# A decoder layer with routed experts: expert rows added into the output by the scatter, instead of stored, reloaded and summed

**Profile.** The page is one execution under the profiler, slowest core; times in us unless marked ns, Lnnn a source line. Parts: engine busy times, 40 slices in busy tenths (PEclk is TensorE's granted clock), DMA queues, the critical chain, the costliest instruction groups (busy, mean ns, idle before and its releaser), DMA issues.

```text
span 319.4 us, 5043 instructions
## 1 busy us (share of the span) xinstructions
PE 269.2 (84%) x1480; PEld 174.5 (55%) x1481; DVE 159.4 (50%) x466; ACT 133.5 (42%) x472; POOL 95.8 (30%) x114
## 2 busy tenths in 40 slices
PE   2997698879797977999989999889878798789952
PEld 1564344445454543667666866667655565557741
DVE  2643526575757463632586388443332334234246
ACT  2345827686868676683053642112122121212210
POOL 3200101212121100001164004457666666664500
PEclk9999969999999999999999999999999989999995
DMA  7999872000000100000001200133222222331166
GB/s 229 271 323 370 258 194 79 2 0 3 0 1 2 51 26 2 0 3 0 3 0 67 68 0 0 27 91 99 82 82 79 86 77 87 82 95 52 66 181 232
DMA packets 20157, 26.89 MB, mean 84 GB/s; under 512 B 2656, under 2 KB 17386, under 8 KB 20138
## 3 DMA queue, kind: packets, MB, share of 16 engines
q1 hardware_dynamic: 15115, 16.98, 17.8%
q0 software_dynamic: 2976, 8.13, 8.7%
q10 hardware_dynamic: 2047, 1.54, 1.5%
HBM read 20.48 MB, written 6.16 MB: 83 GB/s over the span
## 4 chain that ended last, share of the span: by engine, by line
PE 54%; ACT 15%; another core or an unknown queue 9%; DVE 8%; issue 6%; DMA 4%; POOL 2%; SPq 1%; ACTq 0%; DVEq 0%; POOLq 0%
ACT pr_s L943 9%; PE bank L822 7%; PE bank L511 6%; PE bank L479 5%; PE bank L829 5%; PE bank L523 3%; PE bank L504 3%; PE bank L814 2%; PE bank L600 2%; ACT prT L933 2%; PE bank L748 1%; DMA cv_s<-expert_out 1%; PE bank L463 1%; PE bank L481 1%
## 5 line engine op out<-in xcount | busy, mean ns | idle before, releaser
L933 ACT ACTIVATE prT<-bank 128x512 f32<-128x512 f32 (+1 forms) x63 | 31.1, 493 | 87.8 <-PE bank L814 38.3
L943 ACT ACTIVATE pr_s<-bank,mx 128x128 f32<-128x128 f32 x128 | 45.0, 375 | 1.8 <-DVE mx L1182 1.8
L822 PE MATMUL bank<-gu_s,bxT 128*128 x124 | 43.1, 471 | 0.0
L1466 DVE COPY by<-bank 128x256 f32<-128x256 f32 x31 | 13.2, 425 | 54.4 <-remote 23.6
L442 POOL DMA_INDIRECT expert_out<-by,prT x31 | 30.6, 989 | 28.4 <-DVE by L1466 23.8
L437 POOL DMA_INDIRECT qx_s<-ffn_in,prT x31 | 30.2, 976 | 13.9 <-issue 8.8
L511 PE MATMUL bank<-tab,pr_s 128*128 128x128 f32 x128 | 20.8, 285 | 15.4 <-ACT pr_s L943 14.6
L829 PE MATMUL bank<-dn_s,prT 88*128 x124 | 32.3, 384 | 0.0
L361 POOL TENSOR_TENSOR rs<-ve,halfpow 128x1 f32<-128x1 f32 x16 | 9.2, 575 | 75.5 <-DVE ve L1163 75.5
L511 PEld LDWEIGHTS bank<-tab,pr_s 128*128 128x128 f32 x128 | 13.7, 141 | 32.5 <-ACT pr_s L943 26.2
L943 ACT ACTIVATION_READ_ACCUMULATOR pr_s<-bank,mx 128x1 f32 x128 | 27.6, 216 | 0.0
(11 more groups left out here) (172 smaller groups left out, 471.3 us busy)
## 6 DMA issues: line engine op xcount, KB each, us to landing
gu_s<-in_w_gu SPq DMA_DIRECT2D x8, 704.0 KB, 9.9
dn_s<-in_w_dn SPq DMA_DIRECT2D x4, 704.0 KB
qx_s<-in_ctx_in SPq DMA_DIRECT2D x2, 512.0 KB, 9.3
ffn_in<-x_s SPq DMA_DIRECT2D x4, 256.0 KB, 2.1
cv_s<-expert_out SPq DMA_DIRECT2D x4, 256.0 KB, 3.6
gu_s<-expert_out SPq DMA_DIRECT2D x4, 256.0 KB, 5.4
out<-x_s ACTq DMA_DIRECT2D x8, 128.0 KB, 2.2
sgu_s<-in_s_gu_d SPq DMA_DIRECT2D x1, 704.0 KB, 7.8
```

What stands on the lines that cost most here:

```text
L822: last = mm(bank[2 + par][:, 0:2 * I], bxT[:, par, k, :], gu_s[:, k, bass.ds(e, 1), :], start=k == 0, stop=k == KD - 1)
L933: copy = lambda o, i: nc.scalar.activation(o, i, ACT.Copy)
L943: last = nc.scalar.activation(pr_s[:, n % 2, h, :], score_bank(n)[:, h * T:(h + 1) * T], ACT.Exp, bias=mx[:, n % 4, h:h + 1], accum_out=de ...
```

**Timings so far.**

| | before |
|---|---|
| device time, median of 3 | 320.28 us |
| device time of the profiled execution | 321.26 us |
| span of the profiled execution | 319.4 us |
| TensorE busy | 269.2 us (84%) |
| VectorE busy | 159.4 us (50%) |
| ScalarE busy | 133.5 us (42%) |
| GpSimd busy | 95.8 us (30%) |
| mean granted TensorE clock | 0.973 |
| scatters (L442) | 31, 989 ns each on GpSimd |
| gathers (L437) | 31, 976 ns each on GpSimd |

**Reference program.**

```python
x = x + attention(layernorm(x))                 # 16 heads, causal, low-rank projections
x = x + retention(layernorm(x), ctx, ctx)       # 2 heads of 128, decay mask, gate
x = x + ffn(layernorm(x))

def ffn(x):                                     # 1024 tokens, D = 256
    scores = softmax(x @ gate_w.T)              # E = 16 experts
    topk_w, topk_idx = top_k(scores, 2)
    combine = sum(one_hot(topk_idx, E) * topk_w[..., None], axis=1)
    gu = einsum('th,ehj->etj', x, w_gate_up)    # I = 176
    y = einsum('eti,eih,te->th', swiglu(gu, I), w_down, combine)
    gu_s = x @ shared_gate_up                   # the shared network, SI = 352
    return y + swiglu(gu_s, SI) @ shared_down
```

**Change tried.** The router's two weights of each token are written to memory beside the token's input row, so each gather brings the weight of a slot with its row (257 numbers instead of 256; there are two copies of the input rows, one for each choice). The result of a block is multiplied by that weight on its way out of PSUM. The scatter adds the 128 rows to the output rows in memory (`compute_op=ALU.add`) instead of writing them elsewhere; padding slots have a row number out of bounds, and are skipped. Since two blocks can hold the same token, each scatter waits until the one before it has landed, and the first until the output holds the sum of residual and shared network of all tiles. The shared network runs for all eight tiles in front of the expert loop. The reload, the two weighted sums and the last stores are gone. Two smaller parts: the residual of the retention layer is added on VectorE instead of through TensorE (`cross_residual`) and a ScalarE copy, and the hardware loops of TensorE, ScalarE and VectorE over the blocks are written out. A gather now waits until VectorE has copied the block four before it (`dve_block_T`), not only until TensorE has transposed it.

```diff
-        ffn_in = nc.dram_tensor("ffn_in", [B * T, D], f32).ap()
-        expert_out = nc.dram_tensor("expert_out", [DUMMY + BLOCKS * T, D], f32).ap()
+        ffn_in = nc.dram_tensor("ffn_in", [2 * B * T, D + 1], f32).ap()
+        out_rows = out.rearrange("b p d -> (b p) d")
...
         @block.sync
-                sp.dma_start(ffn_in[2 * q * T:2 * (q + 1) * T, :].rearrange("(b p) d -> p b d", b=2),
-                             x1_s[:, 2 * q:2 * q + 2, :]).then_inc(dma_ffn_in, 16)
+                for k in range(2):
+                    sp.dma_start(ffn_in[(k * B + 2 * q) * T:(k * B + 2 * q + 2) * T, 0:D].rearrange("(b p) d -> p b d", b=2),
+                                 x1_s[:, 2 * q:2 * q + 2, :]).then_inc(dma_ffn_in, 16)
+            sp.wait_ge(dve_top2, 1)
+            sp.dma_start(ffn_in[:, D:D + 1].rearrange("(n p) d -> p n d", p=128),
+                         s8[:, 0:2, :].rearrange("p k b -> p (k b)").unsqueeze(2),
+                         allow_slow_non_contiguous=True).then_inc(dma_weights, 16)
+            for t in range(B):
+                sp.wait_ge(dve_shared_added, t + 1)
+                sp.dma_start(out[t, :, :], x_s[:, t, :]).then_inc(dma_out, 16)
             for r in range(RB):
                 sp.wait_ge(dma_scattered[r], 16 * len(range(r, BLOCKS, RB)))
-            for t in range(B):
-                sp.dma_start(yg[t],
-                             expert_out[0:SLOTS, :].rearrange("(k b p) d -> b p k d", k=2, b=B)[t]).then_inc(dma_token_outputs[t], 16)
-            sp.wait_ge(dma_out, 16 * B)
...
         @block.gpsimd
             LAG = RB + 3
-            pool.wait_ge(dma_ffn_in, 16 * PAIRS)
+            pool.wait_ge(dma_ffn_in, 2 * 16 * PAIRS)
+            pool.wait_ge(dma_weights, 16)
             pool.wait_ge(dve_rows, 1)
             for i in range(BLOCKS + LAG):
                 if i < BLOCKS:
                     if i >= RB:
-                        pool.wait_ge(pe_block_T, i - RB + 1)
+                        pool.wait_ge(dve_block_T, i - RB + 1)
                     pool.indirect_dma_start(bx[:, i % RB, :], None, ffn_in[:],
                                             bass.IndirectOffsetOnAxis(ap=idx[:, 0, i:i + 1], axis=0)).then_inc(dma_gathered[i % RB], 16)
                 k = i - LAG
                 if k >= 0:
                     pool.wait_ge(dve_expert_out, k + 1)
-                    pool.indirect_dma_start(expert_out[:], bass.IndirectOffsetOnAxis(ap=idx[:, 1, k:k + 1], axis=0),
-                                            by[:, k % RB, :], None).then_inc(dma_scattered[k % RB], 16)
+                    pool.wait_ge(dma_scattered[(k - 1) % RB], 16 * ((k - 1) // RB + 1)) if k else pool.wait_ge(dma_out, 16 * B)
+                    pool.indirect_dma_start(out_rows, bass.IndirectOffsetOnAxis(ap=idx[:, 1, k:k + 1], axis=0),
+                                            by[:, k % RB, :], None, bounds_check=B * T - 1, oob_is_err=False,
+                                            compute_op=ALU.add).then_inc(dma_scattered[k % RB], 16)
...
         @block.tensor
-            def cross_residual(q):
...
             def cross_out(q):
                 pe.wait_ge(pool_gated, q + 1)
+                if q >= 2:
+                    pe.wait_ge(dve_x2, q - 1)
...
-            for b in range(EARLY):
+            for b in range(B):
                 shared_transpose(b)
-                if b + 1 < EARLY:
+                if b + 1 < B:
                     shared_up(b + 1)
...
-            with pe.Fori(0, FULL) as nth:
+            for nth in range(FULL):
                 for j in range(RB):
                     step(nth * RB + (j + 2), j, nth)
...
-            shared_gate(EARLY)
-            shared_up(EARLY)
-            for b in range(EARLY, B):
-                if b + 1 < B:
-                    shared_gate(b + 1)
-                pe.wait_ge(dve_expert_out, BLOCKS)
-                shared_transpose(b)
-                if b + 1 < B:
-                    shared_up(b + 1)
-                shared_down(b)
...
         @block.scalar
-            for t in range(B):
-                act.wait_ge(dve_second_sum, t + 1)
-                act.dma_start(out[t, :, :], x_s[:, t, :]).then_inc(dma_out, 16)
...
         @block.vector
             def ffn_variance(q):
-                dve.wait_ge(act_x2, q + 1)
+                dve.wait_ge(pe_cross_out, q + 1)
+                V.tensor_tensor(x_s[:, 2 * q:2 * q + 2, :].rearrange("p b d -> p (b d)"), bank[cross_bank[q % 2]][:],
+                                x1_s[:, 2 * q:2 * q + 2, :].rearrange("p b d -> p (b d)"), ALU.add).then_inc(dve_x2, 1)
+                dve.wait_ge(dve_x2, q + 1)
...
             def bT_out(i, par, first=False):
...
+                V.tensor_copy(slot_w[:, i:i + 1], bx[:, i % RB, D:D + 1])
                 V.tensor_copy(bxT[:, par, :, :].rearrange("p k t -> p (k t)"), bank[6 + par][:, 0:D]).then_inc(dve_block_T, 1)
...
             def y_out(i, par, slot, nth):
                 dve.wait_ge(pe_expert_down, i + 1)
                 if not (isinstance(i, int) and i < RB):
                     dve.wait_ge(dma_scattered[slot], 16 * nth)
-                V.tensor_copy(by[:, slot, :], bank[4 + par][:, 0:D]).then_inc(dve_expert_out, 1)
+                V.tensor_scalar_mul(by[:, slot, :], bank[4 + par][:, 0:D], slot_w[:, i:i + 1]).then_inc(dve_expert_out, 1)
...
-            for t in range(0, B, 2):
...
-                for k in range(2):
-                    for u in (t, t + 1):
-                        dve.wait_ge(dve_first_sum, u + 1) if k else dve.wait_ge(dma_token_outputs[u], 16)
-                        V.scalar_tensor_tensor(x_s[:, u, :], yg[u][:, k, :], top_w[k][:, u:u + 1], x_s[:, u, :],
-                                               ALU.mult, ALU.add).then_inc(dve_second_sum if k else dve_first_sum, 1)
```

More of the change, by code:

```diff
@@ L43 @@
 VB = 8 * 2 * DH + DH
-DUMMY = SLOTS
+NOWHERE = 4 * B * T
 RB = 4
 PAIRS = B // 2
-EARLY = 6
 C_ID, C_ROPE, C_HEAD, C_DECAY = 0, 128, 128 + 4 * DH, 128 + 4 * DH + 8
@@ L54 @@
 C_N = C_IOTA + E
-R_THR, R_LOW, R_BLK, R_SLOT, R_TOK, R_DUMMY = (int(v) for v in np.cumsum([0, B, E * E, BLOCKS, T, 2 * B]))
-R_N = R_DUMMY + BLOCKS
+R_THR, R_LOW, R_BLK, R_SLOT, R_TOK = (int(v) for v in np.cumsum([0, B, E * E, BLOCKS, T]))
+R_N = R_TOK + 2 * B
 def constants():
@@ L87, in routing_constants @@
     c[:, R_TOK + B:R_TOK + 2 * B] = p + 1
-    c[:, R_DUMMY:R_DUMMY + BLOCKS] = DUMMY + T * np.arange(BLOCKS) + p + 1
     return c
@@ L222, in decoder_layer @@
             "pe_cross_out dve_x2_var pool_x2_rstd dve_ffn_in pe_ffn_in_T act_ffn_in_T pe_logits").split()]
-        act_x2, pe_shared_up = sem("act_x2"), sem("pe_shared_up")
+        dve_x2, pe_shared_up = sem("dve_x2"), sem("pe_shared_up")
         (dve_logits, act_router_exp, dve_top2, pe_counts, dve_block_experts) = [sem(n) for n in (
@@ L239, in decoder_layer @@
             "pe_expert_down dve_expert_out").split()]
-        dma_token_outputs = [sem(f"dma_token_outputs{i}") for i in range(B)]
-        dve_first_sum, dve_second_sum, dma_out = sem("dve_first_sum"), sem("dve_second_sum"), sem("dma_out")
+        dma_weights, dma_out = sem("dma_weights"), sem("dma_out")
         def carve(t, cols):
@@ L277, in decoder_layer @@
         be = sb("be", [1, 2, BLOCKS])
+        slot_w = sb("slot_w", [128, BLOCKS])
         bei = sb("bei", [1, BLOCKS], i32)
@@ L292, in decoder_layer @@
         num_b = carve(qxr, 2 * B * BLOCKS).bitcast(bf16).rearrange("p (f n b) -> p f n b", f=2, n=2 * B)
[L293 to L297, removed]
+        bx = carve(qxr, RB * (D + 1)).rearrange("p (r n) -> p r n", r=RB)
         bs = carve(prr, 2 * I).rearrange("p (r n) -> p r n", r=2)
@@ L696, in _ @@
             gates(3, 0)
-            cross_residual(0)
             def cross_mix(q):
@@ L722, in cross_out @@
                         last = mm(bank[cross_bank[q % 2]][:, b * D:(b + 1) * D], zT[q % 2][:, k, b, :], wo_s[:, k, :],
-                                  start=False, stop=b == 1 and k == KD - 1, skip_group_check=True)
+                                  start=b == 0 and k == 0, stop=b == 1 and k == KD - 1, skip_group_check=True)
                 last.then_inc(pe_cross_out, 1)
@@ L745, in shared_gate @@
                 pe.wait_ge(act_ffn_in_T, b // 2 + 1)
-                pe.wait_ge(dve_shared_hidden, b - 1) if b >= 2 else pe.wait_ge(act_x2, (b + 1) * PAIRS // 2)
+                pe.wait_ge(dve_shared_hidden, b - 1) if b >= 2 else pe.wait_ge(dve_x2, (b + 1) * PAIRS // 2)
                 for k in range(KD):
@@ L855, in _ @@
             mix_transpose(0)
-            cross_residual(1)
             mix_transpose(1)
@@ L861, in _ @@
             mix_transpose(3)
-            cross_residual(2)
             cross_out(2)
@@ L865, in _ @@
             ffn_transpose(0)
-            cross_residual(3)
             cross_out(3)
@@ L884, in _ @@
                     count_pairs()
-                if b == EARLY - 1:
+                if b == B - 1:
                     pe.wait_ge(dve_block_experts, 1)
@@ L891, in _ @@
```

(35 more changed lines are left out.)

**Effect.** The kernel now needs 12.7% more time.

| | before | after |
|---|---|---|
| device time, median | 320.76 us (10 runs) | 362.09 us (358.4 to 363.94, 10 runs) |
| ratio, 95% interval | | 1.127 [1.122, 1.133] |
| span of the profiled execution | 319.4 us | 356.3 us |
| TensorE busy | 84% | 77% |
| scatter, time of one issue on GpSimd | 989 ns | 1581 ns |

The kernel is slower by an eighth. The GpSimd timeline of the changed kernel (start us, us, operation, idle before it and its inferred releaser) holds what answers to the earlier trace rows and to the scatters of the earlier trace rows: the first scatter, two in the middle of the loop with a gather between them, and the last ones.

What follows compares the result with a forecast made beforehand. The prediction took the serial chain of adding scatters as the limit: first scatter at 219.7 us plus 132 us (7 blocks at 2.8 us, 24 at 4.7 us) gives 352 us, slower by a tenth, range 326 to 388 us.

Steps and rivals of the forecast that it cites:

- a serial adding scatter takes 4.0 to 5.5 us, 4.7 us for a block with rows, and becomes the limit: Expert loop: each scatter waits for the previous landing, exceeding the 2.85 us of a block before; 24 blocks at 4.7 us.
- The predicted loop of 132 us: Expert loop from first scatter at 219.7 us to the end: 7 blocks at 2.8 us and 24 at 4.7 us.
- a plain scatter alone costs 0.97 + 0.30 + 2.44 us, with waking up 3.9 us: Expert loop: GpSimd issue 0.97 us, queue 0.30 us, landing 2.44 us, together 3.7 us, some 3.9 us with waking up.
- the add's surcharge: Expert loop: adding must read the output row before writing; taken as 0.8 us a block over a plain scatter.
- about 7 blocks of padding at 2.8 us: End of the expert loop: perhaps 7 blocks are all padding, their rows skipped, at 2.8 us each.
- the way to the other side: Expert loop: skipped rows shorten issue and landing, adding costs only a write; 2.9 us a scatter, 310 us; faster by over 1%: 0.09.
- the shared tiles move the first scatter by about 4 us: Before the expert loop: two shared tiles cost TensorE about 3.7 us each, partly hidden; first scatter at 219.7 us.
- the tail of 14.6 us goes away: After the last landing at 304.80 us: reload, sums and stores take 14.6 us to the span's end; the change removes them.

**Why the prediction was right, and which of its terms were off.**

**The main cause.** The change is slower since each of 31 scatters that add in memory must land before the next one is issued. From the start of its issue to its landing an adding scatter with rows takes 3.1 to 4.1 us, 3.6 us on the mean, and 0.88 us later the next one starts; the blocks with real rows go at (331.38 - 219.31) / 25 = 4.48 us each, where the kernel before took (302.36 - 215.68) / 30 = 2.89 us. Neither half does it alone. With the add in memory kept and only the wait on the scatter before removed (each pair added to a row of its own), the kernel took 317.5 us; with the wait kept and a plain write in place of the add, 326.9 us; with neither, 318.9 us; with both, the change as it is, 362.1 us. So the wait costs 8 us on plain scatters and 44.6 us on adding ones. In the traces nearly all of the 44.6 us lies in the expert loop: from the first to the last scatter 129.7 us pass with the wait and 86.5 us without it. Adding two rows into one output row, which only the changed kernel does, was not tried apart from the wait; but where each pair had a row of its own, an add with rows was seen to land after 3.95 us, no sooner than here. The lower clock of TensorE in the loop (0.74 to 0.91) isn't the cause either: from the fifth block on, each result lay ready 8.7 us or more before its scatter began.

**Why the two multiply, as the traces have it.** While a scatter lands, GpSimd issues the next gather. For a plain scatter, landing 2.44 us after the start of its issue, the 2.26 us of the two issues and the gap between them hide nearly all of it and 0.75 us of restart remain, and the wait added alone to the kernel before made a block 3.2 us and the kernel 330.9 us. An add has a longer issue (1.59 against 0.99 to 1.01 us) and three times the packets (144 against 48), and lands after 3.6 us on the mean; GpSimd has only 1.59 + 0.30 + 0.99 = 2.88 us to put over that, so some 0.7 us lie open in each block, before the restart of 0.88 us: 4.48 us in all. The serial order itself can't be dropped here, since two blocks may hold the same token. The Trainium skill, "DMA: Bandwidth & Descriptors", section "Rules for kernel authors", says that an accumulating DMA reads its destination and writes it later with nothing held in between, so that another write landing in between is lost, and that one waits for the earlier one's semaphore; no run here left the wait out with shared rows.

**The step "a serial adding scatter takes 4.0 to 5.5 us, 4.7 us for a block with rows, and becomes the limit": right.** It is 4.48 us with rows. The predicted loop of 132 us from the first scatter to the last landing was measured as 129.7 us to the last issue and some 2.7 us to land. That the two agree so closely is luck, as the next two terms show: errors in them cancel. The prediction also put the price mostly on the serial order (a plain scatter at 3.9 us, against 2.85 us a block before) and less on the add (0.8 us), where the wait alone raised a block only from 2.89 to 3.2 us.

**The term "a plain scatter alone costs 0.97 + 0.30 + 2.44 us, with waking up 3.9 us": misread.** The last scatter of the kernel before, in its GpSimd timeline:

```profile
301.08 0.97 POOL L442 DMA_INDIRECT expert_out<-by,prT  x1 [0.53 <-DVE by L1466]
302.36 0.97 POOL L442 DMA_INDIRECT expert_out<-by,prT  x1 [0.30 <-issue]
```

It is issued at 302.36 us, just where the chain's piece of 2.44 us of DMA begins. That piece thus holds the issue already, and the 0.97 us ahead of it belong to the scatter before. (For the same reason the pace before was 2.89 us a block, and not 2.85.) A plain scatter in series costs 2.44 + 0.75 = 3.2 us, as the wait added alone showed (330.9 us, where the misread figure, with a restart of 0.88 us, had led to 372 us). The estimate for the add came out well by luck, because a second term was off the other way: the add's surcharge was taken as 0.8 us a block, and is 4.48 - 3.32 = 1.2 us against a plain scatter with the same wait in the changed kernel.

**The term "about 7 blocks of padding at 2.8 us": too low.** The last six scatters, not seven, carry no row (0.01 MB in all six), and they follow each other at (349.03 - 331.38) / 5 = 3.53 us. To skip all 128 rows saves GpSimd next to nothing (1.55 against 1.59 us of issue), its packets are not fewer (864 for the six, 144 each, as for a full one), and the empty scatter still lands 2.7 us after its issue began. This also closes the way to the other side that was named, in which skipped rows would make issue and landing short and the kernel 310 us. The Trainium skill, "DMA: Bandwidth & Descriptors", section "Anatomy of one DMA — SWDGE (gpsimd) path", gives about 2.0 us as the part of a DMA that doesn't depend on its size; the plain scatter that moves no row agrees, with 2.11 us from issue to landing; the adding one, with 2.7 us, lies above it.

**The term "the shared tiles move the first scatter by about 4 us": too low.** The first scatter came at 219.31 us instead of 215.68 us, but the front of the profiled execution before was slowed by a lower granted clock (0.85 from 40 to 60 us, so partly at the lower of TensorE's two levels, with 93 matmuls done there; the changed kernel has 1.00, the upper level, and 113). With the same front code and a clock of 1.00 there, the kernel before with only the wait added issued its first scatter at 211.77 us, so the change moves it by about 7.5 us. Little of the two tiles hid in the wait for the first gather: the gathers are issued from 199.28 us on, and TensorE reaches the first block at 211 us, still busy with the shared network until then; with the front of before at the full clock, TensorE waited only 0.7 us for that gather. That 219.31 us lies so near to the 219.7 us predicted is luck: the slowed front had put the starting point of 215.68 us late by about as much as the two tiles were taken too short.

**The term "the tail of 14.6 us goes away": right in kind, too large.** From the last landing to the end, about 349.03 + 2.7 = 351.7 to 356.3 us, 4.6 us still pass in the changed kernel without work on any engine that the profile counts, so the end gave back 9.8 us from the last issue on. What these 4.6 us are was not tried. Most of what the end gave back went to the later first scatter (about 7.5 us), which fits that the kernel with neither wait nor add took 318.9 us, the same as the kernel before within what can be measured. The predicted sum ended with the last landing. The 10 us between the 352 us predicted and the 362 us measured are these 4.6 us, the 1.8 us by which the span of 356.3 us is shorter than the 358.07 us of its execution, and the 4.0 us by which that execution lies below the median of 362.09 us.

**What to carry to other kernels.**

Before transfers are put in series, compare the time from the start of an issue to the landing with what the issuing engine has to do in between: only the excess and the restart are paid, but they are paid each time. An add in memory costs on both sides at once, in the issue and in the landing, so it can be free where adds overlap and dear where they must wait for each other. When a DMA's piece in a chain of waits is read as a landing, look in the timeline for the issue it starts with, or the issue is counted twice.

**What the runs showed of the hardware.**

An indirect scatter with an add takes 1.59 us of GpSimd to issue against 1.01 us without it, both with a bounds check, and 144 packets against 48. A scatter whose 128 rows are all out of bounds still takes 0.98 us (plain) or 1.55 us (add) to issue and lands 2.11 or 2.7 us after the start of its issue. GpSimd took 0.74 to 0.88 us from a landing to the start of the next indirect transfer, against 0.30 us between two that don't wait. A landing isn't needed for it: the first scatter of the changed kernel began 0.89 us after VectorE's write that it waited for, and in the kernel before, where a scatter has only this one wait and no bounds check, the one at 301.08 us began 0.27 us after it. What makes the difference was not tried.
